# Routing of a mixture-of-depth layer: two batch pairs apart on sixteen partitions, with row numbers from one-hot products

## The edit

Batches 0 and 1 (pair 0) and batches 2 and 3 (pair 1) are routed one after the other. A pair's logits lie transposed on 16 partitions, a tile on each, so a step is one operation of VectorE that caps and sums, and a 16 by 16 matmul. Pair 0 begins with chunks 6 and 7 of the first attention still to do; its steps stand between their pieces on TensorE and VectorE. Pair 1 has its steps beside the light network. All comparisons are on GpSimd, with rows that a broadcast transfer brings from DRAM. The list of chosen rows is made by comparing slot numbers with 1 to 256 and multiplying by tile and row numbers; two indirect transfers for each batch then gather the rows, and two scatter them back into zeroed DRAM, from where a plain load brings them to be added. The last batch's heavy network stands between the first products and the first chunk of the second attention.

```diff
 
...
+            def save_rows(c):
+                sp.wait_ge(logit_ready, c + 1)
+                sp.dma_start(by_tile(rows_norm, 4 * c, 4), normed[:, 4 * c:4 * c + 4, :]).then_inc(rows_saved, 16)
+
+            def list_logits(g):
+                sp.wait_ge(logitT_sb, g + 1)
+                sp.dma_start(logit_list[g], logitT[:, g, :]).then_inc(listed, 16)
+                sp.wait_ge(listed, 16 * (g + 1))
+                if g == 1:
+                    sp.wait_ge(S[0]["pv"], 2 * CHUNKS)
+                sp.dma_start(logit_rows[g].rearrange("p b n -> p (b n)"),
+                             logit_list[g].rearrange("t n -> (t n)").partition_broadcast(P)).then_inc(rows_in[g], 16)
+
+            def load_heavy(b):
+                sp.wait_ge(scattered[b], 32)
+                sp.dma_start(normed[:, 8 * b:8 * b + 8, :], by_tile(rows_back, 8 * b, 8)).then_inc(gathered, 16)
+                sp.wait_ge(gathered, 16 * (b + 1))
+
+            sp.wait_ge(set_ready, 5)
             for b in range(BATCH):
-                store_heavy(b)
-                if b + 2 < BATCH:
-                    load_picked(b + 2)
+                sp.dma_start(by_tile(rows_back, 8 * b, 8), normed[:, 0:8, :]).then_inc(zeroed, 16)
+            for g in range(2):
+                for c in range(4 * g, 4 * g + 4):
+                    save_rows(c)
...
+            def compare(g, first, last):
+
+                for k in range(first, last):
+                    n = GROUP * g + k
+                    if k == 0:
+                        pool.wait_ge(rows_in[g], 16)
+                        pool.wait_ge(S[0]["hT_ps"], CHUNKS)
+                    if n >= 2:
+                        pool.wait_ge(counted, n - 1)
+                    pool.tensor_scalar(larger16[n % 2], logit_rows[g][:, k // 8, :], logit[:, n:n + 1], None,
+                                       ALU.is_lt).then_inc(compared, 1)
+
+            def gather(b):
+                pool.wait_ge(row_of_ready, b // 2 + 1)
+                pool.wait_ge(rows_saved, 16 * CHUNKS)
+                if b >= 2:
+                    pool.wait_ge(heavy_T, b - 1)
+                for j in range(2):
+                    pool.indirect_dma_start(picked[b % 2][:, j, :], None, rows_norm,
+                                            bass.IndirectOffsetOnAxis(ap=row_of[:, b // 2, 2 * (b % 2) + j:2 * (b % 2) + j + 1], axis=0),
+                                            bounds_check=BATCH * TOKENS - 1, oob_is_err=False).then_inc(picked_in[b % 2], 16)
+
+            def scatter(b):
+                pool.wait_ge(heavy_done, b + 1)
+                if b == 0:
+                    pool.wait_ge(zeroed, 64)
+                else:
+                    pool.wait_ge(scattered[b - 1], 32)
+                for j in range(2):
+                    if j:
+                        pool.wait_ge(scattered[b], 16)
+                    pool.indirect_dma_start(rows_back,
+                                            bass.IndirectOffsetOnAxis(ap=row_of[:, b // 2, 2 * (b % 2) + j:2 * (b % 2) + j + 1], axis=0),
+                                            heavy_y[b % 2][:, j, :], None, bounds_check=BATCH * TOKENS - 1,
+                                            oob_is_err=False).then_inc(scattered[b], 16)
+
+            def route_and_heavy():
+                compare(0, 9, GROUP)
+                compare(1, 0, 4)
+                gather(0)
+                gather(1)
+                compare(1, 4, GROUP)
+                gather(2)
+                scatter(0)
+                gather(3)
+                row_rstd(S[1], 1)
+                scatter(1)
                 row_rstd(S[1], 2)
+                scatter(2)
                 row_rstd(S[1], 3)
...
-                for c in range(CHUNKS - 2, CHUNKS):
-                    scales(c)
+                    if l == 0 and c >= 5:
+                        compare(0, *[(0, 2), (2, 4), (4, 7)][c - 5])
+                scales(CHUNKS - 2)
                 if l == 0:
-                    route_rows()
+                    compare(0, 7, 9)
+                scales(CHUNKS - 1)
+                if l == 0:
+                    route_and_heavy()
             gate_norm()
...
                 keys16(S[1])
-
-                def save_rows(b):
-                    for i in range(2):
-                        act.wait_ge(rows_ps, 2 * b + i + 1)
-                        act.activation(logit_rows[:, b, i * 512:(i + 1) * 512], score[i][:, :], ACT.Copy).then_inc(rows_sb, 1)
-
...
                     if n + 1 < len(ROUTE_BLOCKS):
-                        with act.Fori(0, 2) as i:
-                            light_chunk(i + 2 * n, True)
...
@@ -692,8 +724,16 @@
                     evac_q(s, l, 1, m)
                 normalize(s, 2)
                 evac_maxT(s, 0)
+                if l == 1:
+                    heavy_gelu(BATCH - 1)
+                    act.preload_act_table_set("natural_log_exp_and_others")
                 for c in range(CHUNKS):
                     chunk_step(s, l, step, c)
+                    if l == 0 and c == 5:
+                        route_exp(0, 0)
+                    if l == 0 and c >= 6:
+                        route_log(0, c - 6)
+                        route_exp(0, c - 5)
                 inverse(s, step, CHUNKS - 1, 1)
...
-            def compare(n, b, e):
-
-                if not (isinstance(n, int) and n == 0):
-                    dve.wait_ge(counted, n * 4 + (e - 3))
-                dve.tensor_scalar(larger16[e], logit_rows[:, b, :], logit[:, ds(n * 4 + e, 1)], None,
-                                  ALU.is_lt).then_inc(compared[1], 1)
+            by_batch = lambda ap: ap.rearrange("p (b c) -> p b c", b=2)
+
...
+            def iterate(g, i):
+
+                if i in iters_before:
+                    dve.wait_ge(exps_ready, 4 * g + iters_before.index(i) + 1)
+                    last = exps[:, g, P:P + 1]
+                else:
+                    dve.wait_ge(sum_ready[g], i)
+                    last = route_sum[g]
+                dve.scalar_tensor_tensor(out=capped[:, g, :], in0=exps[:, g, 0:P], scalar=last, in1=eighth[:, :],
+                                         op0=ALU.min, op1=ALU.mult, accum_out=part_sum[:, g:g + 1]).then_inc(part_ready[g], 1)
+
...
+            def one_hot(g, k):
+
+                n = GROUP * g + k
+                if n >= 4:
+                    dve.wait_ge(hot_used, n - 3)
+                dve.tensor_scalar(hot16[n % 4], slots16, slot_of[:, k:k + 1], None, ALU.is_equal).then_inc(hot_ready, 1)
...
             def add_heavy(b):
 
-                dve.wait_ge(light_added, 2 * CHUNKS)
-                dve.wait_ge(gathered[b], 16 * 8)
-                dve.tensor_tensor(x[:, 8 * b:8 * b + 8, :], x[:, 8 * b:8 * b + 8, :], heavy_rows[b % 2][:, :, :],
-                                  ALU.add).then_inc(mixed, 1)
...
+            def last_queries_6():
+
+                iterate(0, 0)
+                route_stats_of(4)
+                iterate(0, 1)
+                row_max(s0, 7, 0)
+                iterate(0, 2)
+                divide(s0, 5, 1)
+                iterate(0, 3)
+                route_rows_of(4)
+                iterate(0, 4)
+                iterate(0, 5)
+                row_max(s0, 7, 1)
+                iterate(0, 6)
+                divide(s0, 6, 0)
+                iterate(0, 7)
+                add_to_x(s0, 0, 5, 0)
+                iterate(0, 8)
+                iterate(0, 9)
+                add_to_x(s0, 0, 5, 1)
+                iterate(0, 10)
+                route_logits_of(4)
+                iterate(0, 11)
+                route_stats_of(5)
+                relevel(0, 0)
+
...
+            def last_queries_7():
+
+                route_rows_of(5)
+                iterate(0, 12)
+                iterate(0, 13)
...
+                iterate(0, 23)
+                relevel(0, 1)
...
+            def after_queries():
+
+                route_rows_of(6)
+                iterate(0, 24)
+                divide(s0, 7, 1)
+                iterate(0, 25)
+                route_logits_of(6)
+                iterate(0, 26)
+                iterate(0, 27)
+                add_to_x(s0, 0, 7, 0)
+                iterate(0, 28)
+                iterate(0, 29)
+                add_to_x(s0, 0, 7, 1)
+                iterate(0, 30)
+                route_stats_of(7)
+                for i in range(31, 36):
+                    iterate(0, i)
+                relevel(0, 2)
+                route_rows_of(7)
+                route_logits_of(7)
+                for i in range(36, 40):
...
+                route_begin(1)
+                iterate(0, 41)
+                route_first(1)
+                for i in range(42, 50):
+                    iterate(0, i)
+                relevel(0, 3)
+
+            def beside(r):
+
+                if r == 0:
+                    pick_limit(0)
+                if r == 1:
+                    pick_flags(0)
+                if r == 2:
+                    pick_ties(0)
+                if r == 3:
```

(289 more changed lines are left out.)

782 lines of the change are left out of this document (361 added, 421 removed).

## What the kernel has to compute

```python
x = x + tanh(g_xattn[0]) * L0_xattn(layernorm(x), ctx)
x = x + tanh(g_ffn[0]) * L0_ffn(layernorm(x))          # the layer below
x = x + tanh(g_xattn[1]) * L1_xattn(layernorm(x), ctx)
x = x + tanh(g_ffn[1]) * L1_ffn(layernorm(x))

def coor_descent_route(x, routing_token, num_tokens):
    s = jnp.einsum('bnd,d->bn', x, routing_token)
    constant = EPS * jnp.log(jnp.asarray(K_ROUTE, dtype=s.dtype))
    b0 = -jax.nn.relu(s)
    def step(carry, _):
        a_prev, b = carry
        a = constant - EPS * jax.nn.logsumexp((s + b) / EPS, axis=-1, keepdims=True)
        b = -jax.nn.relu(s + a)
        return ((a, b), None)
    (a, b), _ = jax.lax.scan(step, (a0, b0), None, length=50)
    scores = jnp.exp((s + a + b) / EPS)
    sel_scores, sel_idx = jax.lax.top_k(scores, num_tokens)
    return (sel_scores + stop_gradient(1.0 - sel_scores), sel_idx)

light_out = ffn(x, gamma_light, w1_light, b1_light, w2_light, b2_light)
sel_scores, sel_idx = coor_descent_route(x, routing_token, 256)
routed = x[batch_range, sel_idx]
routed_out = ffn(routed, gamma_heavy, ...) * sel_scores[..., None]
return light_out + zeros_like(x).at[batch_range, sel_idx].set(routed_out)
```

## Baseline

| what | before |
|---|---|
| median of three runs | 858.72 us (855.81 to 860.68) |
| profiled execution | 860.62 us, span 858.8 us, mean granted clock 0.869 |
| PE busy | 643.8 us (75%) |
| DVE busy | 522.2 us (61%) |
| ACT busy | 421.9 us (49%) |
| POOL busy | 340.0 us (40%) |
| chain that ended last | PE 42%, issue 20%, POOL 18%, DVE 10%, ACT 6%, DMA 2% |
| DMA queue of indirect transfers | 3072 packets, 2.13 MB |

### One profiled run, no edit

How to read it: one execution, slowest core, us unless ns; L and a number is a source line. 1 busy time by engine, 2 the same in 40 slices (tenths; PEclk the granted TensorE clock), 3 DMA queues, 4 the chain that set the end, 5 groups by cost and what they waited for, 6 DMA issues and landing times.

```text
span 858.8 us, 12278 instructions
## 1 busy us (share of the span) xinstructions
PE 643.8 (75%) x3658; PEld 368.2 (43%) x3660; DVE 522.2 (61%) x1692; ACT 421.9 (49%) x919; POOL 340.0 (40%) x411
## 2 busy tenths in 40 slices
PE   5489999985888844968678999985776676766662
PEld 3234444444666633757323444344433343333331
DVE  3534887757454540022334676565379999999993
ACT  3456667330434412223447677441676565666652
POOL 2100331131555537756061232222025555666654
PEclk9769999898786986989869999897979888999985
DMA  9500000000000001110000000000000010010101
GB/s 294 206 1 2 1 2 1 2 1 0 1 1 0 2 4 51 52 41 26 13 13 1 1 2 1 1 1 0 0 1 0 0 49 0 0 49 0 49 0 49
DMA packets 15525, 19.73 MB, mean 23 GB/s; under 512 B 2246, under 2 KB 13938, under 8 KB 15222
## 3 DMA queue, kind: packets, MB, share of 16 engines
q1 hardware_dynamic: 11524, 16.14, 5.5%
q0 software_dynamic: 3072, 2.13, 0.9%
q10 hardware_dynamic: 882, 0.89, 0.4%
HBM read 15.96 MB, written 9.45 MB: 30 GB/s over the span
## 4 chain that ended last, share of the span: by engine, by line
PE 42%; issue 20%; POOL 18%; DVE 10%; ACT 6%; DMA 2%; POOLq 1%; ACTq 0%; SPq 0%; DVEq 0%
PE bank L1295 8%; POOL arena L473 5%; PE bank L1338 4%; PE bank L1375 4%; DVE max L858 3%; PE bank L1355 3%; PE bank L1357 3%; POOL rows_in L420 3%; POOL x L466 3%; POOL arena L480 3%; PE bank L1421 2%; PE bank L1449 2%; PE bank L1587 2%; PE bank L1413 2%; ACT arena L560 2%
## 5 line engine op out<-in xcount | busy, mean ns | idle before, releaser
L858 DVE TENSOR_REDUCE max<-bank 128x8 bf16<-128x512 f32 x128 | 79.4, 683 | 104.1 <-PE bank L1310 76.9
L1150 DVE MAX8 arena<-arena 128x8 f32<-128x256 f32 x256 | 95.1, 411 | 12.7 <-ACT arena L734 8.6
L1154 DVE MATCH_REPLACE8 arena<-arena 128x256 f32<-128x256 f32 x256 | 102.7, 405 | 0.0
L1295 PE MATMUL bank<-arena,kvqo 128*128 128x512 f32 x128 | 69.7, 677 | 12.2 <-ACT arena L560 12.2
L473 POOL TENSOR_TENSOR arena<-arena 128x512 f32<-128x512 f32 x32 | 40.7, 1272 | 90.5 <-ACT arena L752 90.5
L1375 PE MATMUL bank<-kvqo,arena 128*128 128x256 f32 x256 | 70.3, 407 | 4.2 <-DVE arena L868 4.2
L371 POOL TENSOR_SCALAR var_eps<-mean_var 128x4 f32<-128x4 f32 x16 | 4.3, 269 | 164.3 <-DVE mean_var L848 164.2
L407 POOL TENSOR_SCALAR arena<-big,logit 128x1024 bf16<-128x1024 f32 x16 | 46.9, 2943 | 48.3 <-ACT big L620 44.2
L1629 PE MATMUL bank<-gate_all,arena 128*128 128x256 f32 x128 | 47.7, 508 | 22.9 <-ACT arena L745 22.9
L1338 PE MATMUL bank<-qT,k_diag 32*128 32x512 f32 x256 | 51.7, 695 | 11.4 <-ACT maxT L577 9.8
L1616 PE MATMUL bank<-gate_all,arena 128*128 128x256 f32 x128 | 37.7, 419 | 23.4 <-ACT arena L758 23.0
(11 more groups left out here) (225 smaller groups left out, 1492.2 us busy)
## 6 DMA issues: line engine op xcount, KB each, us to landing
out<-x SPq DMA_DIRECT2D x4, 1024.0 KB, 4.4
x<-in_x SPq DMA_DIRECT2D x1, 3072.0 KB, 21.2
heavy_w<-in_heavy_w SPq DMA_DIRECT2D x1, 2048.0 KB, 11.6
arena<-rows_in SPq DMA_DIRECT2D x4, 257.0 KB
x<-in_x SPq DMA_DIRECT2D x2, 512.0 KB, 8.8
kvqo<-in_kvqo SPq DMA_DIRECT2D x2, 512.0 KB, 8.1
kvqo<-in_kvqo SPq DMA_DIRECT2D x1, 1024.0 KB, 13.6
rows_out<-arena SPq DMA_DIRECT2D x4, 256.0 KB, 2.1
```

What stands on the lines that cost most here:

```text
L858: dve.tensor_reduce(max16[:, :, slot0:slot0 + 2], quad[i][:, :].rearrange("p (t h k) -> p t h k", t=CHUNK_TILES, h=2), AX_X, ALU.max).then ...
L1150: dve.max(top8[:, r, br, :], cols).then_inc(top_step, 1)
L1154: dve.match_replace(cols, top8[:, r, br, :], cols, FOUND).then_inc(top_step, 1)
L1295: mm = pe.matmul(front[m][:, :], Wq[l][:, k, m * P:(m + 1) * P], hT[:, k, :], start=(k == 0), stop=(k == KH - 1))
```

## Timing with the edit

The kernel now needs 5.4% more time.

The changed kernel took 902.27 us in the median of four runs (901.97 to 904.51), against 857.26 us for the kernel before beside it: 5.3% more by these medians, and a ratio of 1.054 on record, 95% interval 1.05 to 1.058. The profiled execution took 901.97 us with a span of 900.1 us, 41.3 us above the span before.

What follows compares the result with a forecast made beforehand. The prediction held that chains of waits, not any engine, bound the kernel where the change acts. Its terms, 35 + 6 - 26 - 8 = +7 us, led to 865 us, range 844 to 886.

Steps and rivals of the forecast that it cites:

- The light network begins near 262 us, 35 us later: From chunk 6 of the first attention at 156.3 us, pair 0's steps and other work delay the light network's start by 35 us.
- Its stretch of 83 us grows by an estimated 6: The light network's stretch, 83 us before, takes 6 us more because pair 0's list is made in it.
- The 100.5 us to the second attention shrink: Behind the light network, four heavy batches of 17 us and 6 for lists save 26 us; the fourth fills 8 idle.
- Pair 0's steps hide between the attention's pieces: First attention, chunks 6 and 7: steps at about 1.1 us each, 20 us less, about 846 us; faster by over 0.5%: 0.36.
- The estimate of 1.5 us for each of 50 steps, plus 31 us: Before the light network: 1.5 us per pair 0 step; 31 us for four new levels, keys and values, pair 1's start, stops.

## Afterwards

### Why the prediction was wrong: GpSimd's comparisons were priced as a few stops, and cost 29 us

The prediction was 865 us (844 to 886), 7 us slower than before; the kernel took 902.27 against 857.26 us. The direction was right, the size was not. The sum was 35 us more up to the light network, 6 more in it, 26 and 8 less behind it; from the same points of work the traces give 49.9 and 20.5 more, 31.5 less, and 2.3 more in the rest: 41.2 us.

**The main cause.** Two costs make up the loss of 45 us. The larger is that all 32 comparisons of 1024 columns stand in GpSimd's one queue, at 2.84 us each: with each of them cut to 128 columns, all else in place, the kernel took 873.1 us, 29 us less. The other is that the batches are routed as two chains, so that 50 more steps are taken one after the other: with 46 of pair 0's 50 steps left out as well, it took 854.3 us, 19 us less again. That is the time of the kernel before. In that run the light network still began 21.9 us later than before (239.0 against 217.1), but then took what it took before (93.3 against 92.9); the 29.8 us saved between it and the second attention's second block of scores pay for the late start. Most of the late start was there at the last logits already (227.7 us against 209.1). What it consists of (round trips for the scales, new levels, a lower clock) the runs do not part.

**"The light network begins near 262 us, 35 us later."** It began at 267.0 us, 5 us behind the forecast, but 49.9 us later than before: the 227.0 us from which the 35 were counted are the transposes of the second chunk, and the first stand at 217.1. This misreading alone is 9.9 us of what the sum missed. The 262 came near, but by a sum that was counted wrongly: the prediction took all of pair 0's steps to lie ahead of that point, and they were then done only at 281.7 us, with pair 1's first step at 285.1. The list of operations has light transposes after step 40; the sum had set them after step 49. Of the 49.9 us, 14.0 went with short comparisons and 14.0 more with the 46 steps left out.

**"Its stretch of 83 us grows by an estimated 6."** This is the step that failed. By these points the light network would have ended at 351 us; it ended at 380.4. Counted from its first transposes it took 113.4 us against 92.9 before, 20.5 more, as against 6 estimated for pair 0's list. With comparisons of 128 columns it was 96.4 us: 17 of the 20.5 us were comparisons. The prediction knew their price, 2.94 us on the page before, but used it only for scales that queue behind them in the attention's end. It did not ask when 32 of them would be done, while the kernel before had 16 on GpSimd and 16 on VectorE. TensorE takes its counts in its fixed order between the steps, so each comparison that comes late holds up the steps and the light network together. Pair 0's last four began at 274.8 us, and pair 1's fifth and sixth behind four gathers at 319.5.

**Was it GpSimd's rate, or how the comparisons are placed?** With every second one back on VectorE the kernel took 887.2 us, 15 us less, though VectorE is in the chain of the steps too. With four buffers instead of two it took 902.3 us, as without. So the time of the comparisons on GpSimd is what costs, and two more buffers do not hide it. Their places have a part in it that no run took away: GpSimd stood idle for 14.3 us, waiting for a count of TensorE's, before it began pair 0's last four. Nor is all of the 29 us waiting in a queue: ten of the hundred steps met the start of a long comparison and took 6.6 us more in all than usual ones; with short comparisons none did.

**"The 100.5 us to the second attention shrink", by 26 and 8 us.** Nearly right: up to the second attention's second block of scores 31.5 us were saved. The short lists of rows, the few indirect transfers and the fourth batch's new place all lie in this stretch, and no run took them apart; what they saved was given back ahead of them.

**"Pair 0's steps hide between the attention's pieces", the strongest way to the faster side.** They do hide in part: with the steps moved behind the attention, where a bare one takes 0.65 us, the kernel took 914.3 us, 12 us more. The estimate of 1.5 us for each of 50 steps, plus 31 us, came out near the measured start by luck, since its parts were others: with 46 steps left out the start moved by 14.0 us, 0.3 us for each.

**The second attention** took 1.2 us longer from its second block of scores on. The last two batches are added by VectorE inside its chunks 1 and 3, which the prediction gave no price; the chain of waits of the changed kernel has one of them.

```profile
533.09 3.18 DVE x L1125 x8
```

What these additions cost by themselves no run shows; the stretch as a whole hardly grew.

**One more loss is seen, not priced.** TensorE, waiting for the steps, was granted 0.66 of its clock between 155 and 267 us, against 0.82 between 155 and 227 us in the kernel before. Eight products of the same shape took 0.99 us in the full attention, where the granted clock was 1.00 (2.4 GHz), and 1.87 us beside the steps, where it was 0.50 (1.2 GHz); the changed kernel's chain of waits has both.

```profile
101.73 0.99 PE bank L1521 x8
...
198.06 1.87 PE bank L1521 x8
```

With short comparisons it was granted 0.72 up to the light network, and 0.78 with the 46 steps left out too, so the clock rose with each loss that was taken away. How much of the loss is the clock and how much the waits, the runs do not part.

### What to carry to other kernels

Before a serial chain is split in two to fill idle time, add up what each queue must finish by when: here the engine with the most idle time, GpSimd, got twice the number of operations that are slow on it, and each had a fixed place in TensorE's order, so its lateness became everyone's. Look at the rate of the same operation on both engines in the profile before moving it. And judge a change by its parts: the new lists and transfers stand where 31.5 us were saved, the split of the routing where 70 were lost; the lists beside one chain of steps, with comparisons shared between GpSimd and VectorE, were not run. Last, count the runs of a line before two traces are set side by side: two points that were not the same piece of work moved 10 us from one stretch to the next here.

### What the runs showed of the hardware

A comparison of 1024 float32 columns with one value for each partition took 2.84 us on GpSimd and 0.74 us on VectorE, 3.8 times as long. The Trainium skill, "GPSIMD Engine Reference", section "Engine selection", calls GpSimd about half as fast as VectorE for two inputs and "roughly line-rate" for one; for this operation with one input the measurement says otherwise.

A small step of VectorE, 0.34 us, took 1.18 us when it began together with one of GpSimd's comparisons. The timeline of VectorE in the changed kernel shows one that began 0.07 us behind the comparison at 274.81 us, and the next, in the midst of the same comparison, at its usual length.

```profile
274.88 1.18 DVE L1014 SCALAR_TENSOR_TENSOR capped<-exps,bank,eighth 16x128 f32<-16x128 f32 x1 [0.49 <-PE bank L1600]
...
276.36 0.34 DVE L1014 SCALAR_TENSOR_TENSOR capped<-exps,bank,eighth 16x128 f32<-16x128 f32 x1 [0.29 <-PE bank L1600]
```

Ten of the hundred steps were above 0.5 us, 10.0 us in all where ten usual ones take 3.4; with comparisons of 128 columns none was. The Trainium skill, "SBUF — State Buffer", section "SBUF: two separate sides", says that VectorE with two SBUF inputs and GpSimd lock a shared pair of ports, and that the loser blocks for the whole instruction. Some 0.85 us of delay agrees with a lock at the start; the step at 276.36 us, which ran in the midst of a comparison of 2.84 us, does not agree with one held for all of it, as far as the profile's rough spans on GpSimd tell.
